# Mask loads moved from GpSimd to SyncE, a table of unpacked words, one-hop maxima rows, and expert weights issued ahead of rows

**Trace summary.** One profiled execution on the slowest core, in us unless ns is written; L12 is line 12 of the kernel. 1 busy time (PEld: TensorE's weight loads), 2 busy tenths in 40 slices (PEclk: granted clock), 3 DMA queues, 4 the chain that ended last, 5 costly groups with the idle time before them and its releaser, 6 DMA issues.

```text
span 833.4 us, 25212 instructions
## 1 busy us (share of the span) xinstructions
PE 594.3 (71%) x7467; PEld 434.7 (52%) x7468; DVE 461.7 (55%) x1380; ACT 248.9 (30%) x619; POOL 308.7 (37%) x397
## 2 busy tenths in 40 slices
PE   2378676777647888999977594975976950788870
PEld 1166565666532333333356393773865940777760
DVE  5456566778576444312157858848659561333434
ACT  2444452222102433444411323313313220332320
POOL 5245545665644433444400030430332334333340
PEclk9688888999768999999999696966957955999995
DMA  3188775544623777322200000000000004687765
GB/s 100 20 246 231 205 200 130 105 101 109 138 63 101 206 202 209 78 62 58 60 3 1 0 5 1 4 28 0 4 28 2 10 27 123 198 271 230 255 206 155
DMA packets 78366, 86.96 MB, mean 104 GB/s; under 512 B 11449, under 2 KB 57081, under 8 KB 78297
## 3 DMA queue, kind: packets, MB, share of 16 engines
q1 hardware_dynamic: 56652, 55.92, 23.9%
q10 hardware_dynamic: 16908, 20.37, 7.6%
q0 software_dynamic: 4736, 9.79, 6.4%
HBM read 70.14 MB, written 15.90 MB: 103 GB/s over the span
## 4 chain that ended last, share of the span: by engine, by line
PE 45%; DMA 16%; DVE 16%; issue 10%; SPq 5%; POOLq 3%; POOL 2%; ACT 1%; DVEq 1%; ACTq 0%
PE bank L658 8%; PE bank L768 6%; DMA mk<-in_mask 6%; DMA w_s<-in_W 6%; PE bank L669 5%; PE bank L652 4%; PE bank L804 4%; PE bank L627 4%; PE bank L868 2%; POOLq L272 2%; PE bank L614 2%; DVE mx L1144 1%; PE bank L746 1%; PE bank L879 1%; POOL routed L548 1%
## 5 line engine op out<-in xcount | busy, mean ns | idle before, releaser
L512 POOL TENSOR_TENSOR q<-qT,head 128x512 f32<-128x512 f32 x138 | 146.0, 1060 | 129.4 <-PE bank L658 103.7
L971 ACT ACTIVATE pT<-bank 128x1024 f32<-128x1024 f32 x69 | 70.7, 1024 | 106.1 <-PE bank L658 106.1
L1144 DVE TENSOR_REDUCE mx<-bank 128x8 f32<-128x1024 f32 x69 | 84.2, 1221 | 19.4 <-PE bank L627 19.0
L627 PE MATMUL bank<-kv,q 64*128 64x128 f32 x1104 | 93.1, 316 | 0.0
L1200 DVE TENSOR_TENSOR state<-state,bank 128x256 f32 x69 | 29.1, 421 | 108.2 <-PE bank L669 106.6
L627 PEld LDWEIGHTS bank<-kv,q 64*128 64x128 f32 x1104 | 78.8, 216 | 10.0 <-issue 2.5
L614 PE MATMUL bank<-cw,wk 128*128 128x128 f32 x138 | 39.4, 373 | 61.7 <-DVE kv L1140 42.2
L658 PE MATMUL bank<-q,kb 64*128 64x512 f32 x276 | 79.8, 655 | 1.6 <-DMA kb<-kvd 0.8
L516 POOL DMA_DIRECT2D mk<-in_mask x69 | 39.8, 577 | 80.6 <-DVE kv L1140 50.7
L556 POOL TENSOR_TENSOR a1T<-eye,mdT 128x256 f32<-128x256 f32 x16 | 13.0, 814 | 151.4 <-DVE mdl L1357 151.4
L573 POOL DMA_INDIRECT pairs<-ys,dest x39 | 37.4, 959 | 76.6 <-DVE ys L1468 72.4
(11 more groups left out here) (318 smaller groups left out, 1138.7 us busy)
## 6 DMA issues: line engine op xcount, KB each, us to landing
hkB<-in_ctxT SPq DMA_DIRECT2D x32, 384.0 KB, 3.2
hkA<-in_ctxT SPq DMA_DIRECT2D x32, 352.5 KB, 4.3
w_s<-in_W ACTq DMA_DIRECT2D x39, 256.0 KB, 3.8
w_s<-in_W SPq DMA_DIRECT2D x39, 256.0 KB, 3.5
kvd<-kv ACTq DMA_DIRECT2D x69, 132.0 KB, 2.6
vb<-kvd SPq DMA_DIRECT2D x69, 68.0 KB, 1.9
cw<-in_ctxT SPq DMA_DIRECT2D x69, 64.0 KB, 2.3
mk<-in_mask POOLq DMA_DIRECT2D x69, 64.0 KB, 3.7
```

The costliest lines, as they stand in the source:

```text
L512: return pool.tensor_tensor(q8[s][:], qT[:, bass.ds(b * S, S)].unsqueeze(1).to_broadcast([P, PAIRS, S]), head8[:].unsqueeze(2).to_broadcas ...
L627: mm = pe.matmul(EB[s][:, half, p * P:p * P + P], q8[s][r, 2 * p:2 * p + 2, :], kv[s][r, 0:KW], start=True, stop=True)
L971: act.activation(pT[s][:].rearrange("k p n -> k (p n)"), EB[s].rearrange("k h n -> k (h n)"), ACT.Exp).then_inc(s_exp, 1)
L1144: dve.tensor_reduce(mx[s][:], EB[s].rearrange("p h (j k) -> p (h j) k", k=KW), AX.X, ALU.max, negate=True).then_inc(s_nb, 1)
```

**Timings so far.**

| What | Value |
|---|---|
| median of 3 runs | 833.22 us (829.49 to 838.59) |
| profiled execution | 834.92 us, span 833.4 us, granted TensorE clock 0.849 |
| busy: PE, DVE, POOL, ACT | 594.3, 461.7, 308.7, 248.9 us |
| chain of waits: DMA mk<-in_mask | 6% of the span |
| chain of waits: DMA w_s<-in_W | 6% of the span |
| mask loads (GpSimd's queue) | 69 of 64 KB, 3.7 us from issue to landing |
| skipped keys hkA (SyncE's queue) | 32 of 352.5 KB, 4.3 us |
| TensorE busy in 343 to 419 us | 75.11 of 76 us |
| clear of `state` on DVE | 243.88 to 250.98 us |
| first rows issued by SyncE; first expert matmul | 700.8 us; 710.4 us |

**Computes.**

```python
# x (32, 64, 128), ctx (32, 1601, 128), mask (32, 1, 1, 1601)
x = x + xattn(ctx, ctx, layernorm(x), mask)     # 16 heads of 8:
    # energy = where(mask == 0, 1e-20, q @ k.T);  softmax(energy / sqrt(8)) @ v;  @ Wo.T + bo
x = x + memory(layernorm(x))                    # 4 heads of 32, chunks of 64
x = x + experts(layernorm(x))                   # gate, top 2 of 8, W1 (128 -> 512), relu, W2
```

**Change tried.**

- The mask load of each window is issued by SyncE, right behind the window's columns and in front of the skipped keys, and no longer by GpSimd.
- The table holds one word for each window and use (slot, batch, window, start) in four rows, and an engine reads three words into three registers at once. Before, three values were packed in one word and each engine shifted and masked them out, and worked out the start.
- The maxima rows go from `mt` straight to `mall`, one transfer for each of the six rows, three on ScalarE's queue and three on SyncE's. Before, they went through DRAM. `mall` is laid out with its four blocks outermost.
- The blank rows are issued by ScalarE on a semaphore of their own, no longer by GpSimd after its scatters, and SyncE issues the first four experts' `w1` before it waits for the scattered rows.

```diff
-        table = sb("table", [1, 3, TRIPS], I32)
-        slotf = sb("slotf", [1, ITEMS])
-        packf = sb("packf", [1, 3, TRIPS])
+        table = sb("table", [1, 4, ITEMS], I32)
...
-            mall = sb("mall", [P, B, 4 * KW], BF16, stack=st1)
+            mall = sb("mall", [P, 4 * B, KW], BF16, stack=st1)
...
+        def fresh_registers(eng):
+            return [eng.alloc_register(f"word{next(fresh)}") for k in range(R)]
...
-        def slots_of(eng, t, row=0):
-            word = eng.value_load(table[0:1, row, bass.ds(t, 1)], min_val=0, max_val=2 ** (R * SLOTBITS) - 1)
-            return [keep(eng, (word >> (SLOTBITS * k)) & (2 ** SLOTBITS - 1), B) for k in range(R)]
-
-        def batches_of(eng, t):
-            return [keep(eng, b - (b >> 5), B - 1) for k, b in enumerate(slots_of(eng, t))]
-
-        def windows_of(eng, t):
-            word = eng.value_load(table[0:1, 1, bass.ds(t, 1)], min_val=0, max_val=2 ** (R * WINBITS) - 1)
-            return [keep(eng, (word >> (WINBITS * k)) & (2 ** WINBITS - 1), WINDOWS - 1) for k in range(R)]
-
-        def starts_of(eng, t):
-            return [keep(eng, SK - KW - KW * c + (KW * WINDOWS - SK) * ((c + 4) >> 4), SK - KW)
-                    for k, c in enumerate(windows_of(eng, t))]
+        def fetch(eng, row, first, regs):
+            eng.reg_load(regs, table[0:1, row, bass.ds(first, R)])
+
+        def words(eng, row, first, top):
+            regs = fresh_registers(eng)
+            fetch(eng, row, first, regs)
+            return [held(reg, top) for reg in regs]
+
+        SLOT_, BATCH_, WINDOW_, START_ = range(4)
...
+        def turned_row(eng, t, half):
+            eng.dma_start(mall[3 * half + t:3 * half + t + 1, :, :], mt[:, t, half, :]).then_inc(s_mr, 16)
...
-                return [ctxT[bass.ds(b, 1), :, bass.ds(k0, KW)].rearrange("a p n -> p (a n)")
-                        for b, k0 in zip(batches_of(sp, t), starts_of(sp, t))]
+                return [(ctxT[bass.ds(b, 1), :, bass.ds(k0, KW)].rearrange("a p n -> p (a n)"),
+                         mask[bass.ds(b, 1), bass.ds(k0, KW)].rearrange("a n -> (a n)").partition_broadcast(P))
+                        for b, k0 in zip(words(sp, BATCH_, R * t, B - 1), words(sp, START_, R * t, SK - KW))]
...
-            for s, cols in enumerate(windows(0)):
+            for s, (cols, held_keys) in enumerate(windows(0)):
                 sp.dma_start(cw[s][:], cols).then_inc(s_cw[s], 16)
+                sp.dma_start(mk[s][:], held_keys).then_inc(s_mk[s], 16)
             for s in range(R):
                 sp.dma_start(hkA[s][:], headA(s)).then_inc(s_hk[s], 16)
             def fill_a(it, sums):
-                for s, cols in enumerate(windows(it + 1)):
+                for s, (cols, held_keys) in enumerate(windows(it + 1)):
                     sp.wait_ge(s_v, R * it + 1 + s)
                     sp.dma_start(cw[s][:], cols).then_inc(s_cw[s], 16)
+                    sp.wait_ge(s_kTm, R * it + 1 + s)
+                    sp.dma_start(mk[s][:], held_keys).then_inc(s_mk[s], 16)
                     if s < sums:
                         sp.wait_ge(s_sumA, R * it + 1 + s)
                         sp.dma_start(hkA[s][:], headA(R * it + R + s)).then_inc(s_hk[s], 16)
...
-            sp.wait_ge(s_mrd, 48)
             sp.wait_ge(s_init, R + 2)
-            for part, (lo, hi) in enumerate(((0, 4), (4, B))):
-                sp.dma_start(mall[0:6, lo:hi, :], mrd[lo:hi].rearrange("b h t j n -> (h t) b (j n)")).then_inc(s_mr[part], 16)
+            for t in range(3):
+                sp.wait_ge(s_split, t + 1)
+                turned_row(sp, t, 1)
...
             sp.wait_ge(s_tiles, 2)
-            sp.wait_ge(s_routed, 16 * (2 * TILES + E))
-            sp.wait_ge(g["tile_done"], 1)
...
+            for j in range(NW):
+                weights(j)
+            sp.wait_ge(s_routed, 16 * 2 * TILES)
+            sp.wait_ge(s_ends, 16 * E)
+            sp.wait_ge(g["tile_done"], 1)
             for j in range(NT + 2):
                 if j < NT:
                     rows(j)
-                if j >= 2:
+                if j >= NW + 2:
                     weights(j - 2)
...
-            def mask_in(b, k0, s):
-                pool.dma_start(mk[s][:], mask[bass.ds(b, 1), bass.ds(k0, KW)].rearrange("a n -> (a n)").partition_broadcast(P))\
-                    .then_inc(s_mk[s], 16)
-            firsts = batches_of(pool, 0)
-            for s, k0 in enumerate(starts_of(pool, 0)):
-                mask_in(firsts[s], k0, s)
+            firsts = words(pool, BATCH_, 0, B - 1)
             for s in range(R):
                 blocks_of(firsts[s], s).then_inc(s_q8, 1)
             with pool.Fori(0, n - 1) as it:
-                bs, ks = batches_of(pool, it + 1), starts_of(pool, it + 1)
+                bs = words(pool, BATCH_, R * it + R, B - 1)
                 for s in range(R):
-                    pool.wait_ge(s_kTm, R * it + 1 + s)
-                    mask_in(bs[s], keep(pool, ks[s], SK - KW), s)
                     pool.wait_ge(s_E, R * it + 1 + s)
                     blocks_of(keep(pool, bs[s], B - 1), s).then_inc(s_q8, 1)
             pool.memset(mall[:].bitcast(F32), 0.0).then_inc(s_init, 1)
-            firsts = batches_of(pool, 0)
+            firsts = words(pool, BATCH_, 0, B - 1)
...
-            pool.wait_ge(s_tiles, 1)
-            pool.wait_ge(s_fill, 16)
-            for e in range(E):
-                r = pool.value_load(end_t[0:1, e:e + 1], min_val=0, max_val=E * SLOTS - P)
-                pool.dma_start(routed[bass.ds(r, P), :], blank[:]).then_inc(s_routed, 16)
...
-                    pe.matmul(EB[s][:, half, :], onesb[:, half, :], mall[:, bass.ds(b, 1), :].rearrange("p a n -> p (a n)"),
+                    pe.matmul(EB[s][:, half, :], onesb[:, half, :], mall[:].rearrange("p (j b) n -> p j b n", b=B)[:, :, bass.ds(b, 1), :].rearrange("p j a n -> p j (a n)"),
...
-            pe.wait_ge(s_mr[0], 16)
+            pe.wait_ge(s_mr, 96)
             pe.wait_ge(s_nb, R * n)
             pe.matmul(bank[7][0:1, 0:1], ones[0:1, 0:1], ones[0:1, 0:1], start=True, stop=True)
             trip_b(0, True)
-            pe.wait_ge(s_mr[1], 16)
-            pe.matmul(bank[7][0:1, 0:1], ones[0:1, 0:1], ones[0:1, 0:1], start=True, stop=True)
...
+            act.wait_ge(s_init, R + 2)
             for t in range(3):
                 act.wait_ge(s_split, t + 1)
-                act.dma_start(mrd[:, :, t, :, :].rearrange("b h j n -> j b h n"), mt[:, t, :, :]).then_inc(s_mrd, 16)
+                turned_row(act, t, 0)
...
             act.wait_ge(g["total_psum"], 1)
+            act.wait_ge(s_tiles, 1)
+            act.wait_ge(s_fill, 16)
+            for e in range(E):
+                r = act.value_load(end_t[0:1, e:e + 1], min_val=0, max_val=E * SLOTS - P)
+                act.dma_start(routed[bass.ds(r, P), :], blank[:]).then_inc(s_ends, 16)
             act.activation(pw[:, 1, :], ldiff[:], ACT.Exp).then_inc(s_lexp, 1)
             act.wait_ge(s_tiles, 2)
...
-            v.step(dve.tensor_copy(slotf[:], bank[1][0:1, 0:ITEMS]))
+            v.step(dve.tensor_copy(table[:, 0, :], bank[1][0:1, 0:ITEMS]))
+            v.step(dve.tensor_scalar(table[:, 1, :], bank[1][0:1, 0:ITEMS], B - 1.0, None, ALU.min))
             v.link(dve.tensor_tensor(wlf[:, 0, :], lane_i[0:1, :], bank[2][0:1, 0:ITEMS], ALU.subtract))
-            v.link(dve.tensor_scalar(wlf[:, 1, :], wlf[:, 0, :], WINDOWS - 1.0, None, ALU.min))
...
-            for row, lo, hi, x_, bits in words:
-                xt_ = x_.rearrange("a (t r) -> a t r", r=R)
-                v.step(dve.scalar_tensor_tensor(packf[:, row, lo:hi], xt_[:, :, 1], float(2 ** bits), xt_[:, :, 0], ALU.mult, ALU.add))
...
-            for row, lo, hi, x_, bits in words:
-                xt_ = x_.rearrange("a (t r) -> a t r", r=R)
-                v.step(dve.scalar_tensor_tensor(table[:, row, lo:hi], xt_[:, :, 2], float(4 ** bits), packf[:, row, lo:hi], ALU.mult, ALU.add))
-            v.wait()
+            v.step(dve.tensor_scalar(table[:, 2, :], wlf[:, 0, :], WINDOWS - 1.0, None, ALU.min))
+            v.link(dve.tensor_scalar(wlf[:, 1, :], wlf[:, 0, :], -float(KW), float(SK - KW), ALU.mult, ALU.add))
+            v.link(dve.tensor_scalar(table[:, 3, :], wlf[:, 1, :], 0.0, None, ALU.max))
...
-                            bs = slots_of(dve, 0)[0:2] if first else slots_of(dve, it, 2)
+                            bs = words(dve, SLOT_, 0, B)[0:2] if first else words(dve, SLOT_, R * it - 1, B)
```

More of the change, by code:

```diff
@@ L47 @@
 ITEMS = B * WINDOWS + 4
-TRIPS = ITEMS // R
-SLOTBITS, WINBITS = 6, 4
 VC = 17
@@ L112, in build @@
         kvd = nc.dram_tensor("kvd", (ITEMS, P, KVC), F32, kind="Internal").ap()
-        mrd = nc.dram_tensor("mrd", (B, 2, 3, 4, KW), BF16, kind="Internal").ap()
         pairs = nc.dram_tensor("pairs", (2 * TOK + 6, D), F32, kind="Internal").ap()
@@ L231, in build @@
             "window_in", "wmask_in", "skipped_keys_in", "kv_stored", "kb_in", "vb_in"))
```

(40 more changed lines are left out.)

**Estimate beforehand.** The prediction took the first pass to be bound by a chain of waits through late mask loads on GpSimd; savings of 12 + 8 + 5 + 3 + 8 = 36 us gave 797 us, stated as 798, range 780 to 822 us.

**Effect.** Change in run time: -6.8%.

The changed kernel takes 776.56 us (median, 772.83 to 779.31) beside 831.36 us for the kernel before on the same chip: a ratio of 0.9324, 95% interval 0.925 to 0.9397. The forecast was 798 us, with a range of 780 to 822 us.

The account below looks back on a forecast made before the run.

Parts of the forecast that it names:

- SyncE would issue the mask within half a microsecond, and the later trips give 12 us: First pass, later 88 us (12 trips, 7.3 us each against 6.0 undisturbed): masks issued by GpSimd over 4 us late; 12 us saved.
- The first 11 trips give 8 us: First pass, first 95 us: DMA engines already 73% busy, masks queue on SyncE's ring behind 352 KB of skipped keys; 8 us saved.
- The feared case: First 11 trips: masks wait in SyncE's program and ring, land 2 us later; +44 us, about 850 us; slower by over 1%: 0.04.
- The second pass gives 5 us: Second pass: TensorE idles 10 us of the first 84, where it and VectorE decode words, and 1 of the next 76; 5 us saved.
- Table and first masks give 2 us: Start of the kernel, at the table's making and first masks: 2 us saved.
- Between the passes 1 us: Between the passes: VectorE's state clear (7.10 us) and adds behind it gate the first accumulation, not the maxima's loads; 1 us saved.
- Before the experts 8 us: Before the experts: blanks on ScalarE and weights already in move the first expert matmul from 710.4 to near 702; 8 us saved.

**Why the forecast gain was right in direction and too small.**

**The main cause.** The kernel went from 831.36 to 776.56 us, and 35.6 of the 55.8 us between the two spans lie in the first pass. There the trips waited for the program that GpSimd runs in order, unpacking of table words included, and VectorE was held beside it; the change took both the unpacking and the mask loads out of the way. In the kernel before, GpSimd issued the first mask of one trip at 191.15 us, of the next at 197.46 and of the one behind it at 206.46:

```profile
197.46 0.57 POOL L516 DMA_DIRECT2D mk<-in_mask  x1 [1.50 <-DVE kv L1140]
...
198.05 1.72 DVE L1150 TENSOR_TENSOR mst<-mst,mx 128x8 f32 x1 [0.23 <-DVE mx L1144]
...
206.46 0.58 POOL L516 DMA_DIRECT2D mk<-in_mask  x1 [3.40 <-DVE kv L1140]
```

In these two trips, 15.3 us together, six query blocks of 1.05 us and six mask issues of 0.57 us took 9.7 us, and GpSimd stood idle for 1.5 and 3.4 us while its words were unpacked (the key step named in the brackets was long over): 14.6 of 15.3 us. The late trips (those behind the eleventh) took 8.2 us on average, 96.08 us for 35 windows. Now they take 6.06 us, the pace of VectorE and TensorE.

**Neither part does it alone.** The first pass (from the first to the last key step) took:

| | masks on GpSimd | masks on SyncE |
|---|---|---|
| packed words | 192.6 us | 196.4 us |
| three words per read | 173.6 us | 157.1 us |

The masks moved by themselves gave a kernel of 834.48 us, no faster than before (ratio 1.0054, interval 1.0006 to 1.0101), since SyncE then spent 4.4 us of each trip between its last mask and its next columns, mostly unpacking words. Unpacked words by themselves, with the masks left on GpSimd, took 19 us from the first pass, and the masks then another 16.5. And with SyncE alone reading packed words again in the changed kernel's first pass, that pass went back to 194.6 us: SyncE's decoding is worth 37.5 us once the masks are on its queue. With VectorE alone reading packed words it took 158.9 us, 1.8 more than 157.1.

**"SyncE would issue the mask within half a microsecond, and the later trips give 12 us": 25.3 us, the step that failed.** It is the largest miss, 13.3 us: without it the time would have been about 790 us, inside the range of 780 to 822. Two things were wrong in it. The first is the count of trips: the forecast divided a stretch of 88 us by 12 trips and had 7.3 us for each, but those 12 trips (35 windows) took 96.1 us, 8.2 us a trip. From its 7.3 it took 1.0 of the 1.3 us above the undisturbed 6.0 us. The trips fell to 6.06 us, nearly all of the way, from 8.2 and not from 7.3. The second is the mechanism, which held only in part: the late mask was real, and SyncE now issues it 0.2 to 1.3 us behind the end of the key step that frees its buffer. But with the words unpacked and the masks left on GpSimd the masks already came in time, and that gave 9.6 us. The other 15.7 us came only when the mask issues left GpSimd, by a hold of VectorE that the forecast did not have (next paragraph).

TensorE's granted clock has a share that no run separates: it was 0.87 of the upper level (2.4 GHz) in the late trips before and is 1.00 now. Three stretches of the kernel before:

```profile
153.25:210.25 57.00, 41.63 (x450) 34.44 (x446) 43.63 (x67) 12.45 (x45) 35.11 (x46) 0.97 0.50 103
212.00:220.00 8.00, 7.38 (x60) 6.30 (x60) 4.41 (x9) 1.64 (x6) 4.72 (x6) 0.68 0.45 82
220.00:234.00 14.00, 9.69 (x85) 8.17 (x86) 8.18 (x14) 2.62 (x10) 10.55 (x8) 0.76 0.62 172
```

(Columns: length, then the busy time of TensorE's matmuls and weight loads, VectorE, ScalarE and GpSimd; clock, DMA, GB/s.) In the first of them the trips averaged 7.8 us, behind it 8.8 and 9.7. So at most some 5 of the 25.3 us (an estimate: 8.2 less 7.8 us a trip, for 35 windows) lie where the clock was low. It does not explain the 15.7 us, since with the words unpacked and the masks on GpSimd it was 1.00 too, at 7.41 us a trip.

**What a mask load on GpSimd cost was read only in part.** The forecast saw a mask issued 4 us late. With unpacked words and the masks still on GpSimd, the masks were in time and the late trips took 7.41 us all the same. What held them was VectorE: an update of 8 columns with both inputs in SBUF that takes 0.18 us alone took 1.66 us where GpSimd's query block ran and its mask issue followed, and the key step waited behind it. These updates came to 16.4 us in all, beside the 15.7 us to be explained. The kernel before had them too, 9.7 us in its late trips, partly hidden behind the 8.8 us in which VectorE waited there for masks. Mask loads that GpSimd issued into tiles nobody reads, in an otherwise changed first pass, brought the same hold (1.70 us) and late trips of about 7.5 us, with 0.4 us of waiting for masks in 85 us.

The Trainium skill, SBUF — State Buffer, section "Who interferes with whom", says that a VectorE instruction with two SBUF inputs contends with a GpSimd instruction that reads SBUF, by an exclusive lock. The traces agree for the query block of 1.05 us: beside blocks with no mask issue behind them, where the masks had been moved alone, two updates took 0.89 and 0.65 us and ended with the block they ran beside (the three blocks of the first line end at 241.53):

```profile
238.49 3.04 POOL L516 TENSOR_TENSOR q<-qT,head 128x512 f32<-128x512 f32 x3
238.66 0.89 DVE L1147 TENSOR_TENSOR mst<-mst,mx 128x8 f32 x1 [0.22 <-DVE mx L1141]
...
240.91 0.65 DVE L1147 TENSOR_TENSOR mst<-mst,mx 128x8 f32 x1 [0.22 <-DVE mx L1141]
```

Beside a mask issue alone, as at 184.16 us in the kernel before, the update took its 0.17 us. The hold of 1.66 us reaches to the end of the mask issue behind the block; earlier in that kernel (unpacked words, masks on GpSimd; 59.32 us) an update of 0.67 us ended with the block although a mask issue followed, and what keeps VectorE through that issue no run here separates.

**"The first 11 trips give 8 us": 10.3 us.** Near in size. The DMA engines were 80% busy there and are 85% busy now, and the trips still vary between 6.1 and 10.5 us. The feared case, masks stuck in SyncE's program and 44 us lost in these trips, did not come. Where SyncE still decoded, with the masks moved alone, the 11 trips lost 9.5 us (106.0 instead of 96.5), and it was the columns that came late: TensorE waited 35.3 us for them instead of 8.8, while VectorE's waits for masks stayed at 22 us.

**"The second pass gives 5 us": 10.2 us.** The decoding was the right cause, and it was TensorE's. With TensorE alone reading packed words in that pass, it took 6.3 us more in the 11 trips with sums and 2.3 us more in the rest, 8.6 of the 10.2. GpSimd's packed words there cost nothing (77.6 us against 77.3), and VectorE's 1.3 us at most, where two kernels that leave that pass alone show 0.9. The forecast had counted TensorE's idle time and taken half of it, a miss of 5.2 us, which would also have sufficed to bring the time to the edge of the range, 782 us.

**"Table and first masks give 2 us": 5.0 us.** The first key step came at 36.42 instead of 41.44 us. The table is ready 1.4 us earlier (30.23 against 31.65), and SyncE's first columns are issued at 32.80 instead of 36.19, 2.6 us behind the table instead of 4.5.

**"Between the passes 1 us": 1.0 us, by luck.** That is from the last key step to the first addition. VectorE's 7.10 us clear of the state lies there before and after, and the first addition waits for it, as forecast. But from the masked maxima to that addition it was 19.4 us before and 19.9 us after, so nothing of the one-hop rows shows; the gain lies ahead of the maxima, in the last windows of the first pass.

**"Before the experts 8 us": 4.3 us.** This term was too large, for two reasons. The 710.4 us that the forecast took for the first expert matmul was the second tile's; the first began at 707.89 (and the first rows were issued at 701.72, not 700.8). And the blanks were not finished when the scatters were. The timeline after:

```profile
633.80 8.61 ACTq L1014 DMA_DIRECT2D routed<-blank  x8
...
638.54 3.92 SPq L406 DMA_DIRECT2D w_s<-in_W  x4
...
640.83 0.96 POOL L538 DMA_INDIRECT routed<-xs,slot_i  x1 [0.30 <-issue]
...
646.55 5.80 SPq L400 DMA_DIRECT2D xt<-routed  x6
...
651.09 2.04 PE L851 MATMUL bank<-xT,w_s 128*128 128x128 f32 x8 [0.24 <-ACT xT L1022]
```

ScalarE took 8.61 us for the eight issues that took GpSimd 4.32 us. It started 2.3 us behind the last slot indices where GpSimd had started 10.2 us behind them, but the last blank rows left only at 642.03 and took 3.73 us, while GpSimd's last scatter was issued by 641.8. So the rows were issued 15.0 us behind the slot indices instead of 17.65, 2.6 us gained, and the weights already in gave the other 1.6. With this part alone undone, the first expert matmul came 3.75 us later behind the last slot indices. The total of that kernel, 782.64 us, is too near 776.56 us for its interval to show the size. Behind the first expert matmul the time to the end, 125.5 us before and 126.5 now, lies within what kernels with the same end part differ by (123.4 to 129.5 us).

**What to carry to other kernels.**

In a loop where several engines run in lockstep, add up each engine's whole program for a trip or two, table reads and register arithmetic included, and compare it with the trips: 14.6 us on GpSimd against 15.3 measured would have named the limit, and the page of the profile does not count those register instructions as busy. Moving a load to another queue pays only if the new engine's program has room for it: the same move gave nothing with 4.4 us of decoding and turning the loop on that engine, and 16.5 us without. Before such a move, look also at what the old engine's issues hold up on its neighbours: an update of 0.18 us that takes 1.7 beside them is a cost that no wait for the load shows. And when a wait goes away altogether, price the stretch at its undisturbed pace, with the trips counted from one trip border to another: 88 us divided by 12 trips that took 96 us hid 0.9 us a trip here.

**What the runs showed of the hardware that was not expected.**

- Unpacking words in registers is dear: reading two packed words and working out three batches and three starts took SyncE about 3.5 us a trip (207.33 to 210.85 us, with the masks moved alone), its steps 0.02 to 0.28 us each with gaps of about 0.05 us. On TensorE the three batches showed as a stop of 0.88 us.
- A VectorE update of 128x8 elements that takes 0.17 to 0.18 us alone took longer beside GpSimd's query block: 0.65 and 0.89 us with no mask issue behind the block, 1.65 to 1.67 us in the late trips with masks on GpSimd and unpacked words, and up to 2.62 us in the first 11 trips of that kernel. Beside a mask issue alone it took 0.17 us.
- Eight transfers of blank rows, each behind a value load, took 4.32 us to issue on GpSimd and 8.61 us on ScalarE.
- The mask loads landed in a median of 3.7 us from GpSimd's queue in the kernel before and 3.6 us from SyncE's in the changed one, and in one kernel that used both queues in 4.8 and 4.6 us, so the queue itself gave next to nothing. The Trainium skill, DMA: Bandwidth & Descriptors, section "Specifications", gives about 1 us to the first byte on the GpSimd path and about 0.6 us on the other; the difference seen here, from issue to landing, is 0.1 to 0.2 us.
